# One scan moved behind the routed experts, its transposes into the next program, a residual sum moved to GpSimd, and weights of the next program fetched early

### What is the reference?

```python
x = _layernorm(x + _L0_ffn_ref(x, ...))      # 16 routed experts, 2 per token, plus a shared expert
x = _layernorm(x + _L1_attn_ref(x, ...))     # softmax attention, 4 heads, within 128 tokens
x = _layernorm(x + _L1_xattn_ref(x, ctx_2048, ctx_2048, decay))
x = _layernorm(x + _L1_ffn_ref(x, ...))      # 8 routed experts and a shared one
...
def _L0_ffn_ref(...):
    scores = jax.nn.sigmoid(xf @ gate_w.T)   # then two top-k steps choose 2 of 16 experts
    out = shared                             # silu(xf @ sw1) @ sw2
    for e in range(E):
        out = out + combine[:, e:e + 1] * (jax.nn.silu(xf @ w1[e]) @ w2[e])
def _L1_xattn_ref(q, k, v, decay):           # k = v = ctx_2048, so kv = ctx * ctx
    def step(r, inc):
        r = d * r + inc                      # the scan: over the 128 tokens of a batch, independent of x
        return (r, r)
    out = qh * jnp.moveaxis(rs, 0, 1)
```

### Which lines change?

- The 32 scans of `kv` move from the head of VectorE's stream in `experts_0` to its end. Their transposes on TensorE and copies on ScalarE move to the head of `attention_experts_1`.
- The sum of x and the shared expert (`x_sh`) moves from VectorE, ahead of its copies of gathered rows, to GpSimd, behind all its gathers.
- Weights, biases and the first two tiles of expert weights of `attention_experts_1` are fetched in `experts_0`, behind that program's own weights, into buffers that outlive it (`LoadedAhead`). To make room, `r_tok`, `owner`, `over`, `in_part`, `ids` and `in_tile` share the memory of other buffers; the first gathers wait for the shared expert's last readers of `silu_s`.
- In `attention_experts_1` the steps before `u` = 2 project pair `u + 1` before they transpose pair `u + 2`. `y_c` has two buffers. GpSimd issues the early gathers ahead of its memsets, and expert weights are split a step later.

```diff
--- before.py
+++ after.py
+        ahead = LoadedAhead(ctx, nc, ins, sb)
+        kv = sb("kv", [P, KC, NB * P])
         experts_0(nc, signals, ins, sb, need_alone, psum, x_res, ident, gate, rank_e, before, table, idx, top, by_token[:, :, 0],
-                  rows_out, by_token[:, :, 1])
+                  rows_out, kv, ahead)
         attention_experts_1(nc, signals, ins, out, sb, need_alone, psum, x_res, ident, identb, half, idx, top, by_token, rows_out,
-                            router, rms_w, rank_e[:, E0 - E1:])
+                            router, rms_w, rank_e[:, E0 - E1:], ahead, kv)
...
+class LoadedAhead:
...
+    def __init__(self, ctx, nc, ins, sb):
+        self.ins = ins
+        self.w_all = sb("a2_w", [P, 4, KC, D])
+        self.b_qk = sb("a2_b_qk", [P, 2, KC])
+        self.b_v, self.b_o = sb("a2_b_v", [P, D]), sb("a2_b_o", [P, D])
+        self.w_in = sb("a2_w_in", [P, 2, 2, KC, P])
+        self.down_in = sb("a2_down_in", [P, 2, D])
+        self.select = sb("a2_select", [COMB0, TILES1 * P], BF16)
+        self.loaded, self.select_loaded = (ctx.enter_context(nc.semaphore("a2_" + n)) for n in ("loaded", "select_loaded"))
+        self.w_loaded = [Signal(ctx.enter_context(nc.semaphore(f"a2_w_loaded{s}")), 0, 3 * 16) for s in range(2)]
+
+    def fetch_expert(self, sp, t):
+        for n, name in enumerate(("l1m_gate", "l1m_up")):
+            sp.dma_start(self.w_in[:, t % 2, n], self.ins[name].rearrange("(c p) h -> p c h", p=P)[:, :, t * P:(t + 1) * P]) \
+                .then_inc(self.w_loaded[t % 2].sem, 16)
+        sp.dma_start(self.down_in[:, t % 2], self.ins["l1m_down"][t * P:(t + 1) * P]).then_inc(self.w_loaded[t % 2].sem, 16)
+
+    def fetch(self, sp):
+        for k, n in enumerate("qkvo"):
+            sp.dma_start(self.w_all[:, k], self.ins["l1_" + n].rearrange("(c p) n -> p c n", p=P)).then_inc(self.loaded, 16)
+        sp.dma_start(self.b_qk[:], self.ins["l1_bqk"]).then_inc(self.loaded, 16)
+        sp.dma_start(self.b_v[:], self.ins["l1_bv"].broadcast_to([P, D])).then_inc(self.loaded, 16)
+        sp.dma_start(self.b_o[:], self.ins["l1_bo"].broadcast_to([P, D])).then_inc(self.loaded, 16)
+        sp.dma_start(self.select[:], self.ins["select1"].bitcast(BF16)).then_inc(self.select_loaded, 16)
+        for t in range(2):
+            self.fetch_expert(sp, t)
 
...
         decay = sb("decay", [P, KC])
...
-        score_t = sb("score_t", [E0, NB * P])
+        whole_t = sb("score_t", [P, NB * P])
+        score_t = whole_t[0:E0]
         score = sb("score", [P, NB, G0, GE])
         open_score = sb("open_score", [P, NB, G0, GE])
...
         silu_s = sb("silu_s", [P, 2, HC, BANK])
-        r_tok = sb("r_tok", [P, 2, GROUP, D])
+        r_tok = silu_s[:].rearrange("p s c (k t) -> p s (c k) t", t=D)
         r_t = sb("r_t", [P, GROUP, KC, P])
+        owner = r_t[:].rearrange("p k c t -> p (k c t)")[:, 0:MAX_TILES0 * E0].rearrange("p (t e) -> p t e", e=E0)
         a_tok = sb("a_tok", [P, GROUP, HC * P])
         a_t = sb("a_t", [P, GROUP, HC, P])
...
-        dead = kv[:].rearrange("p c t -> p (c t)")
-        ends = np.cumsum([0, 2 * NB * P // 2, 2 * NB * MAX_TILES0])
-        in_part = dead[:, ends[0]:ends[1]].bitcast(BF16).rearrange("p (b t) -> p b t", t=P)
-        ids = dead[:, ends[1]:ends[2]].bitcast(BF16).rearrange("p (b k t) -> p b k t", k=2, t=MAX_TILES0)
...
+        in_part = whole_t[:].bitcast(BF16).rearrange("p (b t) -> p b t", t=P)
+        ids = y_tok[:].rearrange("p s k d -> p (s k d)")[:, 0:2 * NB * MAX_TILES0].bitcast(BF16) \
+            .rearrange("p (b k t) -> p b k t", k=2, t=MAX_TILES0)
         without_x = xt
-        in_tile = sb("in_tile", [P, 2 * NB, MAX_TILES0], BF16)
+        in_tile = a_t[:].rearrange("p k c t -> p (k c t)")[:, 0:NB * MAX_TILES0].bitcast(BF16) \
+            .rearrange("p (b t) -> p b t", t=MAX_TILES0)
 
         tokens = nc.dram_tensor("tokens", [NB * P, D], F32).ap()
...
                 sp.dma_start(w2[:], ins["l0m_w2"].rearrange("(c p) d -> p c d", p=P)).then_inc(w_loaded, 16)
+                ahead.fetch(sp)
 
...
                 pool.wait_ge(source_ready, 1)
+                need(pool, shared, NG - 2, 2)
                 for g in range(NT):
                     need(pool, r_turned, g - 2, 2)
...
+                    if g == 1:
+                        need(pool, shared, NG - 1, 2)
                     for k in range(GROUP):
                         pool.indirect_dma_start(r_tok[:, g % 2, k], None, tokens,
                                                 bass.IndirectOffsetOnAxis(source[:, g * GROUP + k:g * GROUP + k + 1], 0)) \
                             .then_inc(rows_loaded[g % 2].sem, 16)
                 for s in range(2):
                     need(pool, rows_loaded[s], NT // 2 - 1, GROUP * 16)
+                with pool.Fori(0, NG) as g:
+                    for k in range(2):
+                        two = bass.ds(g * 4 + 2 * k, 2)
+                        nc.gpsimd.tensor_tensor(x_sh[:, two], without_x[:, k, bass.ds(g * BANK, BANK)].rearrange("p (b d) -> p b d", d=D),
+                                                x_res[:, two], ALU.add)
...
-                for j in range(NB // 2):
-                    turn_scans(j)
                 pe.wait_ge(ws_loaded, 32)
-                need(pe, s_copied, NB // 2 - 1, 1)
                 raise_shared(0)
                 raise_shared(1)
...
                     .then_inc(exp_done, 1)
-                with act.Fori(0, NB // 8) as i:
-                    for off in range(4):
-                        copy_scans(Unit(i, off, 4))
                 silu_shared(0)
...
-                dve.wait_ge(kv_loaded, 32)
-                for b in range(NB):
-                    dve.wait_ge(squared, KC * (b // 4 + 1))
-                    for kc in range(KC):
-                        at_b = kv[:, kc, b * P:(b + 1) * P]
-                        v.tensor_tensor_scan(at_b, decay[:, kc:kc + 1].broadcast_to([P, P]), at_b, 0.0, ALU.mult, ALU.add) \
-                            .then_inc(scanned.sem, 1)
-
...
-                need(dve, s_turned, NB // 2 - 1, 1)
+                dve.wait_ge(exp_done, 1)
                 for n in range(2):
...
                 step_code(lambda: v.tensor_copy(code[:], coded[:]))
-                need(dve, x_copied, NG - 1, 2)
-                with dve.Fori(0, NG) as g:
-                    for k in range(2):
-                        two = bass.ds(g * 4 + 2 * k, 2)
-                        v.tensor_tensor(x_sh[:, two], without_x[:, k, bass.ds(g * BANK, BANK)].rearrange("p (b d) -> p b d", d=D),
-                                        x_res[:, two], ALU.add)
+                dve.wait_ge(coding, CODING)
...
 
                 steps(dve, step)
+                dve.wait_ge(kv_loaded, 32)
+                for b in range(NB):
+                    dve.wait_ge(squared, KC * (b // 4 + 1))
+                    for kc in range(KC):
+                        at_b = kv[:, kc, b * P:(b + 1) * P]
+                        v.tensor_tensor_scan(at_b, decay[:, kc:kc + 1].broadcast_to([P, P]), at_b, 0.0, ALU.mult, ALU.add) \
+                            .then_inc(scanned, 1)
 
...
-        y_c, y_r = sb("y_c", [P, 2, D]), sb("y_r", [P, 2, D])
+        y_c, y_r = sb("y_c", [P, 2, 2, D]), sb("y_r", [P, 2, D])
...
-                for n in "qkvo":
-                    sp.dma_start(w[n], ins["l1_" + n].rearrange("(c p) n -> p c n", p=P)).then_inc(loaded, 16)
-                sp.dma_start(b_qk[:], ins["l1_bqk"]).then_inc(loaded, 16)
-                sp.dma_start(b_v[:], ins["l1_bv"].broadcast_to([P, D])).then_inc(loaded, 16)
-                sp.dma_start(b_o[:], ins["l1_bo"].broadcast_to([P, D])).then_inc(loaded, 16)
-                sp.dma_start(select[:], ins["select1"].bitcast(BF16)).then_inc(select_loaded, 16)
-                for t in range(TILES1):
+                for t in range(2, TILES1):
                     need(sp, w_split, t - 2, 2)
-                    for n, name in enumerate(("l1m_gate", "l1m_up")):
-                        sp.dma_start(w_in[:, t % 2, n], ins[name].rearrange("(c p) h -> p c h", p=P)[:, :, t * P:(t + 1) * P]) \
-                            .then_inc(w_loaded[t % 2].sem, 16)
-                    sp.dma_start(down_in[:, t % 2], ins["l1m_down"][t * P:(t + 1) * P]).then_inc(w_loaded[t % 2].sem, 16)
+                    ahead.fetch_expert(sp, t)
                 for g in range(NG):
                     for k in range(2):
...
+                def turn_sums(j):
+                    need(pe, s_copied, j - 4, 1)
+                    for b in range(2 * j, 2 * j + 2):
+                        for kc in range(KC):
+                            mm = pe.transpose(psum[:, 4 + j % 4, (b % 2 * KC + kc) * P:(b % 2 * KC + kc + 1) * P],
+                                              kv[:, kc, b * P:(b + 1) * P], ident[:])
+                    mm.then_inc(s_turned.sem, 1)
+
...
-                def step(u):
-                    t, a, h = u + 2, u + 1, u - 2
-                    if 0 <= u <= LAST:
```

(96 more changed lines are left out.)

25 lines of the change are left out of this document (4 added, 21 removed).

### What did one profiled run look like?

One profiled execution on the slowest core, in us unless ns is written; L12 is line 12 of the kernel. 1 busy time (PEld: TensorE's weight loads), 2 busy tenths in 40 slices (PEclk: granted clock), 3 DMA queues, 4 the chain that ended last, 5 costly groups with the idle time before them and its releaser, 6 DMA issues. The chain is left out here.

```text
span 1028.0 us, 19072 instructions
## 1 busy us (share of the span) xinstructions
PE 828.7 (81%) x6562; PEld 566.8 (55%) x6595; DVE 638.1 (62%) x1330; ACT 441.7 (43%) x1002; POOL 439.5 (43%) x716
## 2 busy tenths in 40 slices
PE   3599988868888888887579799923977868989996
PEld 2466665523333333322136688823766757878885
DVE  6566776557787878787288411103767885465564
ACT  1133333316576657667343244413766553322221
POOL 4765443165565656553230644236667551000000
PEclk8799999969898889889589899976998989999999
DMA  3945733033222222220190344551111000000000
GB/s 106 220 88 110 195 76 65 28 78 85 79 74 69 74 69 74 64 69 4 66 373 21 103 126 124 98 171 56 52 52 57 17 0 2 1 21 1 21 21 21
DMA packets 81032, 77.96 MB, mean 76 GB/s; under 512 B 8777, under 2 KB 76321, under 8 KB 80241
## 3 DMA queue, kind: packets, MB, share of 16 engines
q1 hardware_dynamic: 77105, 66.35, 23.7%
q0 software_dynamic: 3840, 10.49, 4.1%
HBM read 40.05 MB, written 11.01 MB: 50 GB/s over the span
## 5 line engine op out<-in xcount | busy, mean ns | idle before, releaser
L1084 DVE TENSOR_REDUCE a_neg_max<-psum 128x2 f32<-128x512 f32 x256 | 166.5, 676 | 44.5 <-PE psum L973 43.5
L1036 ACT ACTIVATE stack<-psum 128x512 f32<-128x512 f32 x256 | 147.0, 596 | 72.3 <-PE psum L983 71.5
L973 PE MATMUL psum<-stack 64*128 64x256 bf16 x512 | 100.7, 297 | 20.8 <-DVE a_neg_max L1084 19.7
L1879 PE MATMUL psum<-by_token,a_w_parts 128*128 128x512 f32 x432 | 112.1, 408 | 0.0
L983 PE MATMUL psum<-stack 64*128 64x256 bf16 x512 | 101.0, 294 | 6.8 <-DMA stack<-a_max_rows 6.2
L947 PE MATMUL psum<-stack,a_v_pad 128*32 128x256 f32 x1024 | 90.8, 430 | 3.8 <-ACT a_max_rows L1011 1.7
L1879 PEld LDWEIGHTS psum<-by_token,a_w_parts 128*128 128x128 f32 x432 | 82.1, 191 | 15.7
L973 PEld LDWEIGHTS psum<-stack 64*128 64x128 bf16 x512 | 33.0, 98 | 97.0 <-DVE a_neg_max L1084 68.3
L1331 POOL DMA_INDIRECT m_r_tok<-tokens,m_source x48 | 45.9, 957 | 82.0 <-DVE m_source L1646 41.8
L578 DVE TENSOR_REDUCE neg_max<-psum 128x4 f32<-128x512 f32 x64 | 43.6, 685 | 47.4 <-PE psum L444 47.4
L498 ACT ACTIVATE probs<-psum 128x512 f32<-128x512 f32 x64 | 38.6, 602 | 64.3 <-PE psum L423 64.3
(11 more groups left out here) (307 smaller groups left out, 1938.6 us busy)
## 6 DMA issues: line engine op xcount, KB each, us to landing
stack<-parts SPq DMA_DIRECT2D x48, 256.0 KB, 5.1
stack<-parts SPq DMA_DIRECT2D x96, 128.0 KB, 2.6
expert_results<-m_y_tok SPq DMA_DIRECT2D x12, 512.0 KB, 2.9
stack<-mask_scratch SPq DMA_DIRECT2D x32, 128.0 KB, 2.7
m_w<-in_l0m_w SPq DMA_DIRECT2D x1, 4096.0 KB, 25.0
m_w<-in_l0m_w SPq DMA_DIRECT2D x1, 2816.0 KB, 21.0
xt<-in_x_t SPq DMA_DIRECT2D x8, 256.0 KB, 6.3
x_res<-in_x SPq DMA_DIRECT2D x1, 2048.0 KB, 10.8
```

Source lines behind the costliest of these rows:

```text
L973: mm = pe.matmul(psum[:, B[n % 2], qc * T1:(qc + 1) * T1], head[:, 0, qc * P:(qc + 1) * P], head[:, 1], start=True, stop=True)
L1036: nc.scalar.activation(probs[:, (n ^ 1) % 8], psum[:, C[n % 2]], ACT.Exp).then_inc(exps.sem, 1)
L1084: nc.vector.tensor_reduce(neg_max[:, j, :, n % 2, n % 8 // 2], psum[:, B[n % 2]].rearrange("p (c t) -> p c t", t=T1), AX.X, ALU.max, negat ...
L1879: mm = pe.matmul(psum[:, (GATE, UP)[n][i % 2]].rearrange("p (b t) -> p b t", t=P), w_parts[:, wp, n, kc, t * P:(t + 1) * P], ht_parts[:, 4 ...
```

### What were the times without the change?

| what | value |
|---|---|
| time, median of 3 (lowest to highest) | 1030.25 us (1029.03 to 1033.13) |
| the profiled execution: time, span | 1029.93 us, 1028.0 us |
| PE busy | 828.7 us (81%) |
| DVE busy | 638.1 us (62%) |
| ACT busy | 441.7 us (43%) |
| POOL busy | 439.5 us (43%) |
| DMA, share of 16 engines' time: SyncE's queue, GpSimd's queue | 23.7%, 4.1% |
| PE busy in 675 to 700 us (by stretches of 5 us) | 1.19, 0, 0, 0, 1.11 us |
| granted TensorE clock in those five stretches | 0.87, 0.50, 0.50, 0.50, 0.50 |

### What happened to the run time?

The kernel now needs 0.72% less time.

The changed kernel took 1024.17 us (median of 6 runs, 1021.01 to 1027.32) beside 1033.32 us of the kernel before (6 runs, 1029.03 to 1034.03). The ratio is 0.9928 with a 95% interval of 0.9907 to 0.9948: faster by about 7.4 us (0.0072 x 1033), half of the 14.7 us that were forecast. (The two medians lie 9.2 us apart, a ratio of 0.9911, which is inside that interval.) The time of 1024.17 us is just outside the range given (1007 to 1023 us).

What follows compares the result with a forecast made beforehand. The prediction took chains of waits between engines, not one busy engine, to bound the kernel where the change acts. 1030.25 us less 6.7 us (`experts_0`) and 8 us (`attention_experts_1`) gave 1015.5 us, range 1007 to 1023 us.

Steps and rivals of the forecast that it cites:

- The first term: Head of `experts_0`: without the scans on VectorE the routing chain starts 6.7 us earlier, and the whole program shifts by that.
- The moved scans and the sums on GpSimd: Tail of `experts_0`: scans of 14.95 us end at about 673.1 us, barely hidden; sums of 8.60 us fall in the same time.
- The feared route to a slower kernel: Tail of `experts_0`: scans and sums run one after the other, 23.55 us, attention gives nothing: 1032 us; slower by over 0.5%: chance 0.04.
- the term of 8 us for the attention program: `attention_experts_1`: earlier gathered rows and earlier first projection, with later pairs hanging on GpSimd's gathers, counted as 8 us in all.
- The loads taken out of the way of the first gathers: Start of `attention_experts_1`: without weight loads in flight the first gathered rows come 1 to 3 us earlier.
- the memsets return some of the gain: Start of `attention_experts_1`: memsets on GpSimd, now in the way, return some of the 1 to 3 us.
- The 32 transposes of the scan: Start of `attention_experts_1`: these transposes fall in the wait for the gathers.
- Projecting the first pair ahead of the second pair's transposes: Start of `attention_experts_1`: the first projection stood behind the second pair's transposes; projecting first gains up to 7.8 us.
- Later pairs hang on the gathers on GpSimd too: Later pairs of `attention_experts_1`: they also depend on GpSimd's gathers, so the program was counted at 8 us in all.

### Why was the prediction half right?

A gain of 14.7 us was forecast: 6.7 us in the program of the routed experts (`experts_0`) and 8 us in the attention program. About 7.4 us were measured, and the time of 1024.17 us lies above the forecast range of 1007 to 1023 us. The first term came about, the second did not.

The scan ahead of the routing was said to hold VectorE 6.7 us too long and the program of the routed experts to shift by that. It did: from 172.4 to 166.4 us, 6.0 us. This is the main cause of the measured gain: with the attention program put back to its old order, its old split of weights and its own loads, the kernel still ran at 0.9949 of the time before (0.9926 to 0.9972), and the program of the routed experts took the same 166.4 us. No kernel has the scan moved alone, but the timelines part it from the sums of x and the shared expert, which moved too: the index list that the gathers wait for is ready 5.7 us earlier after the program's start, and the move of the sums adds 0.3 us behind it, where one of the first four gathers took 1.25 us beside VectorE's sums and 0.94 us without them.

The 0.7 us between 6.7 and 6.0 are within the scatter of single executions (165.6 to 167.6 us with the scan moved). Its parts are seen all the same: counted from the program's start the exponential itself ended 0.3 us later than before, VectorE waited 1.57 us instead of 0.61 us for the index product, and about 0.3 us each came back at the routing's marks and from the sums. The wait for the index product is TensorE's: while TensorE waited 4.62 us for the routing's marks its clock fell (granted 0.58 in 540 to 545 us, where it was 1.00 before), and the next eight products of the shared expert took 5.86 us instead of 3.60 us.

The moved scans and the sums on GpSimd were said to stay hidden behind the last routed tiles, barely. They did: 32 scans took 12.28 us (14.95 us before) and ended 3 us ahead of the next program; the sums took 9.97 us (8.60 us were counted) but began 7.5 us ahead of the scans. The feared route to a slower kernel, scans and sums one after the other, happened in small part only: beside the last 2.5 us of GpSimd's sums two scans took 1.47 and 1.42 us, and the other 30, without sums beside them, 0.39 us each. The Trainium skill, page "SBUF — State Buffer", section "SBUF: two separate sides", says that VectorE and GpSimd take turns on a shared pair of ports, for a whole instruction each, when VectorE's has two inputs in SBUF and GpSimd's reads SBUF. The trace agrees: a scan, with both inputs in SBUF, took 0.39 us alone and up to 1.47 us beside a sum, and a sum took 1.27 to 1.41 us.

The step that failed is the term of 8 us for the attention program. That program gained 1.1 us (347.9 to 346.8 us), of which only 0.4 us arise ahead of the last experts, and it is no more than the scatter. The program works on eight pairs of blocks of 128 tokens, one after the other. The parts of the term were seen rightly where they begin and priced as if they reached the end:

- The loads taken out of the way of the first gathers were counted at 1 to 3 us. They bring the first gathered rows 4.3 us earlier (7.8 against 12.1 us with the loads put back), and 1.3 us are left at the second pair. The rest is lost at once on GpSimd: the first pair's mean and variance are there 10.9 us after the program's start, but GpSimd takes them up at 14.0 us, behind the second pair's gathers and 2.3 us of memsets; with the loads put back the same happens at 15.4 us, with no memset in the way. That the memsets return some of the gain was said; that they and the gathers return about 3 of 4.3 us was not. (The 32 transposes of the scan did fall in the wait for the gathers: they end at 681.7 us, the first gathered rows are used at 683.1 us.) Whether any of the loads' gain reaches the end isn't shown: with the loads put back the attention program took 347.5 us instead of 344.9 us, but 1.5 us of that arise in the unchanged last experts.
- Projecting the first pair ahead of the second pair's transposes was counted at up to 7.8 us. The first projection does come 8.4 us earlier than before. With that order alone put back it comes 6.8 us later, and the attention program takes 346.9 us instead of 346.8 us, so no worth of it is seen. ScalarE runs the first exponentials only after the normalised rows of the third pair, and those wait in GpSimd's stream behind the gathers of the fourth. The 1.7 us by which the first pair's attention was still ahead were lost there, where TensorE, its work done too soon, paused and ran at the lower clock: two groups of products took 1.98 and 3.39 us instead of 1.14 and 1.99 us.
- A part of the change that the prediction passed over, the split of expert weights one step later, makes the attention program look faster for its whole first half: in the kernel before, 3.6 us at the second pair and 3.0 us at the eighth. VectorE then stands 3.2 us for the last split, ahead of the final experts. Alone in the kernel before it gave 1.0010 (0.9991 to 1.0029), and a program of the same 347.9 us.

"Later pairs hang on the gathers on GpSimd too" was written, and it should have set the price. What was tested of it: with half of these gathers left out the attention program is 19.1 us shorter in the execution that was traced, and the whole kernel ran at 0.9765 of the time before (two runs, 12 us apart), while a reordering that left the gathers alone changed the program's length by 0.1 us. What is open: how the last 1 to 2 us of the head start fade between the second and the eighth pair, and the exact share of the loads and the double `y_c` in the 1.1 us; the times don't separate them, as the intervals of these kernels overlap.

### What carries over to other kernels?

A gain at the start of a pipelined stage is to be priced at its pacemaker, not at the instruction that comes earlier: follow the engine that every later step passes through (here GpSimd, with 1.25 us from one gather to the next, in one stream with the statistics of the norms) and ask whether the change takes anything out of that stream. Work taken from ahead of a serial chain that feeds everything else is worth what it holds the chain beyond the chain's other inputs: of the scan's 14.95 us that was 6.7 us here, and 6.0 us of it arrived at the end of the program. A new wait in the profile after a change is no proof of a new cost: undo it alone, as the work it waits for may only have changed its place.

### What did the runs show of the hardware?

- An indirect gather of 128 rows occupied GpSimd for 0.95 us and the next began 0.30 us later, so four take 5 us of its stream. It was so with the DMA engines nearly full (a share of 1.04 in 685 to 690 us, in the kernel before) and nearly idle (0.27 in 695 to 700 us, in the changed one). The Trainium skill, page "DMA: Bandwidth & Descriptors", section "Anatomy of one DMA — SWDGE (gpsimd) path", gives 2.0 us plus bytes over 436 GB/s for a transfer issued from GpSimd, an estimate of 2.3 us for 128 KB. The trace is somewhat above it: the fourth gather was issued at 680.25 us and its rows used at 683.13 us, 2.9 us later. With 2.3 MB of other loads in flight the first rows came 4.3 us later.
- Reordering TensorE's work so that a part of it finishes sooner can lower its clock. With the early projection TensorE was busy 2.14 us in 710 to 715 us and the grant over the next 10 us was 0.67; with the old order it was busy 5.00 us in 710 to 715 us and the grant stayed at 1.00, with nearly the same busy time in those 10 us (8.10 and 8.24 us). The two kernels with the early split of the expert weights show the same: the second group of products took 3.19 us with the early projection and 1.99 us with the old order.
